# A decoder layer with its folded key and value products: another layout of M and N in HBM, and of the probabilities in SBUF

**Profiler page.** One profiled execution on the slowest core, in us unless ns is written; L12 is line 12 of the kernel. 1 busy time (PEld: TensorE's weight loads), 2 busy tenths in 40 slices (PEclk: granted clock), 3 DMA queues, 4 the chain that ended last, 5 costly groups with the idle time before them and its releaser, 6 DMA issues.

```text
span 1390.4 us, 27743 instructions
## 1 busy us (share of the span) xinstructions
PE 1336.3 (96%) x11656; PEld 667.7 (48%) x11656; DVE 1029.1 (74%) x1572; ACT 865.9 (62%) x904; POOL 619.4 (45%) x334
## 2 busy tenths in 40 slices
PE   7889999899999999999999999999999999999989
PEld 5662112377742233377662233268772223258737
DVE  1368999778768878777867878877868888967621
ACT  4539998733458888832448888843338888853310
POOL 1108988500148777700128877810107876920010
PEclk9999999999999999999999999999999999999989
DMA  6740000000220000010040000010040000000020
GB/s 173 240 156 1 2 1 1 2 1 0 67 73 2 2 2 17 2 46 1 0 139 1 2 2 16 2 47 0 1 138 2 2 2 17 2 17 1 1 65 31
DMA packets 38569, 44.48 MB, mean 32 GB/s; under 512 B 5633, under 2 KB 35545, under 8 KB 38425
## 3 DMA queue, kind: packets, MB, share of 16 engines
q1 hardware_dynamic: 38425, 42.48, 9.5%
HBM read 28.18 MB, written 14.29 MB: 31 GB/s over the span
## 4 chain that ended last, share of the span: by engine, by line
PE 80%; POOL 6%; DVE 5%; ACT 4%; issue 4%; DMA 1%; ACTq 0%; SPq 0%; POOLq 0%; DVEq 0%
PE PS L1314 14%; PE PS L1331 11%; PE PS L1440 10%; PE PS L1403 9%; PE PS L1253 8%; PE PS L1280 8%; POOL arena_t L423 4%; PE PS L1191 4%; PE PS L1426 2%; PE PS L1235 2%; ACT arena_t L541 2%; PE PS L1327 2%; PE PS L1220 2%; PE PS L1200 2%; POOL arena_w L415 2%
## 5 line engine op out<-in xcount | busy, mean ns | idle before, releaser
L423 POOL TENSOR_TENSOR arena_t<-arena_t 128x1024 f32<-128x1024 f32 x256 | 556.4, 2179 | 293.7 <-DVE arena_t L902 291.6
L549 ACT ACTIVATE arena_t<-arena_t 128x2048 f32<-128x2048 f32 x256 | 487.9, 1909 | 1.2 <-POOL arena_t L423 0.7
L902 DVE TENSOR_SCALAR arena_t<-PS 128x1024 f32<-128x1024 f32 x256 | 311.3, 1216 | 17.2 <-PE PS L1314 17.1
L1314 PE MATMUL PS<-kq 18*64 18x512 f32 (+1 forms) x4032 | 286.1, 614 | 21.4 <-ACT arena_t L541 17.0
L541 ACT ACTIVATE arena_t<-PS 128x512 f32<-128x512 f32 (+1 forms) x256 | 181.0, 707 | 125.0 <-PE PS L1314 121.4
L1331 PE MATMUL PS<-arena_t,v_aug 128*32 128x512 f32 x2048 | 252.9, 598 | 2.8 <-ACT arena_t L549 2.8
L900 DVE TENSOR_SCALAR arena_t<-PS 128x512 f32<-128x512 f32 x192 | 131.8, 687 | 86.0 <-PE PS L1314 84.6
L1314 PEld LDWEIGHTS PS<-kq 18*64 18x64 f32 (+1 forms) x4032 | 61.2, 131 | 208.1 <-issue 112.3
L399 POOL MEMSET arena_a<- 128x3328 f32 (+1 forms) x8 | 14.7, 1833 | 308.5 <-PE PS L1440 253.5
L1440 PE MATMUL PS<-arena_m,arena_a 128*128 128x256 f32 (+1 forms) x640 | 144.8, 380 | 0.4
L1403 PE MATMUL PS<-arena_m,x_xT 128*128 128x308 f32 x512 | 141.5, 424 | 2.5 <-DVE arena_t L968 2.5
(11 more groups left out here) (118 smaller groups left out, 1246.5 us busy)
## 6 DMA issues: line engine op xcount, KB each, us to landing
arena_m<-m_cols_dram SPq DMA_DIRECT2D x4, 1232.0 KB
arena_m<-n_rows_dram SPq DMA_DIRECT2D x4, 1152.0 KB
arena_w<-in_L_ffn_W_dram SPq DMA_DIRECT2D x4, 1024.0 KB, 8.8
arena_w<-in_L_ffn_W_dram SPq DMA_DIRECT2D x4, 896.0 KB, 4.7
m_cols_dram<-kq SPq DMA_DIRECT2D x4, 616.0 KB, 7.7
n_rows_dram<-kq SPq DMA_DIRECT2D x8, 308.0 KB
m_cols_dram<-arena_t SPq DMA_DIRECT2D x4, 616.0 KB, 8.0
n_rows_dram<-arena_t SPq DMA_DIRECT2D x8, 308.0 KB
```

Of the source, the lines that this page charges most:

```text
L423: pool.tensor_tensor(zt, zt, zt, ALU.mult).then_inc(sem["z_sq_pair"], 1)
L549: act.activation(root[:, q % NBUF, :], root[:, q % NBUF, :], ACT.Sqrt, bias=-1.0).then_inc(sem["rooted"], 1)
L902: dve.tensor_scalar(root[:, q % NBUF, 2 * QW:4 * QW], PS[:, pair_bank(q):pair_bank(q) + 2, :].rearrange("p j q -> p (j q)"), 0.0, 1.0, ALU ...
L1314: mm = pe.matmul(PS[keys:keys + n, bank, :], kT[j * S:j * S + NF, g, kt * P + keys:kt * P + keys + n], qT[j * S:j * S + NF, g, qh * QW:(qh ...
```

**Timings so far.**

| what | value |
|---|---|
| median of 3 runs | 1388.78 us (1387.86 to 1389.5) |
| the profiled execution | 1392.22 us, span 1390.4 us |
| TensorE matmul busy | 1336.3 us, 96% |
| VectorE busy | 1029.1 us, 74% |
| ScalarE busy | 865.9 us, 62% |
| GpSimd busy | 619.4 us, 45% |
| chain that ended last | PE 80%, POOL 6%, DVE 5%, ACT 4%, issue 4%, DMA 1% |
| DMA | 38569 packets, 44.48 MB, under 2 KB 35545, under 8 KB 38425 |

**Task.**

```python
def _L0_xattn_ref(hidden_states, encoder_hidden_states, Wq, Wk, Wv, Wo, bo):
    B, S, D = hidden_states.shape            # 4, 1024, 256
    K = encoder_hidden_states.shape[1]       # 77
    H, Dh = (HEADS, DIM_HEAD)                # 16, 64
    scale = 1.0 / np.sqrt(Dh)
    q = hidden_states @ Wq
    k = encoder_hidden_states @ Wk
    v = encoder_hidden_states @ Wv
...
    scores = jnp.einsum('bhsd,bhkd->bhsk', q, k) * scale
    probs = jax.nn.softmax(scores, axis=-1)
    out = jnp.einsum('bhsk,bhkd->bhsd', probs, v)
    out = out.transpose(0, 2, 1, 3).reshape(B, S, H * Dh)
    out = out @ Wo + bo
    return out
...
x = x + _L0_attn_ref(_layernorm(x, axis=-1), L0_attn_wq, L0_attn_wk, L0_attn_wv, L0_attn_wo)
x = x + _L0_xattn_ref(_layernorm(x, axis=-1), ctx_768, L0_xattn_Wq, L0_xattn_Wk, L0_xattn_Wv, L0_xattn_Wo, L0_xattn_bo)
x = x + _L0_ffn_ref(_layernorm(x, axis=-1), L0_ffn_Wr, L0_ffn_br, L0_ffn_W1, L0_ffn_b1, L0_ffn_W2, L0_ffn_b2)
```

**Change tried.** The tensors in HBM get the shapes of the staged chunks: a chunk of M is stored as 128 rows of 4 x 308 elements, a chunk of N as 77 rows of 4 x 256. Batch b's M is then loaded as eight pieces of 308 columns for each partition. The rows of N, read in order, now stand by group of four heads, then key, then head in the group. The probabilities are written in that order by the subtraction, summed over it, and scaled in it, so that transposes and matmuls pair the same rows as before.

```diff
--- before.py
+++ after.py
@@ -156,8 +156,9 @@
         b1_rows = sb("b1_rows", [FT, P])
         b1_sb = sb("b1_sb", [P, FT])
         b2_sb = sb("b2_sb", [P, C])
-        n_dram = nc.dram_tensor("n_rows_dram", (B, NKEY, C), F32, kind="Internal").ap()
-        m_dram = nc.dram_tensor("m_cols_dram", (B, C, NKEY), F32, kind="Internal").ap()
+
+        n_dram = nc.dram_tensor("n_rows_dram", (B, 4, NK, 4, C), F32, kind="Internal").ap()
+        m_dram = nc.dram_tensor("m_cols_dram", (CT * 4, P, B, 4 * NK), F32, kind="Internal").ap()
 
         PS = ctx.enter_context(nc.psum_tensor("PS", [P, 8, 512], F32))
 
@@ -323,13 +324,12 @@
                 if kind == "n":
                     done_n += 2
                     sp.wait_ge(once["n_out"], done_n)
-                    sp.dma_start(n_dram[i, 4 * part * NK:4 * (part + 1) * NK, :].rearrange("(h k) o -> k h o", h=4),
-                                 n_stage[st]).then_inc(stage_stored[st], 16)
+                    sp.dma_start(n_dram[i, part], n_stage[st]).then_inc(stage_stored[st], 16)
                 else:
                     done_m += 4
                     sp.wait_ge(once["m_out"], done_m)
-                    sp.dma_start(m_dram[:, i * P:(i + 1) * P, 4 * part * NK:4 * (part + 1) * NK].rearrange("b p k -> p b k"),
-                                 m_stage[st].rearrange("p b h k -> p b (h k)")).then_inc(stage_stored[st], 16)
+                    sp.dma_start(m_dram[4 * i + part], m_stage[st].rearrange("p b h k -> p b (h k)")
+                                 ).then_inc(stage_stored[st], 16)
             for st in range(STAGES):
                 sp.wait_ge(stage_stored[st], 16 * stored_in(st, len(CHUNKS)))
 
@@ -344,10 +344,12 @@
                 after(sp, "norm", TH, b)
                 if b:
                     after(sp, "xo", T, b - 1)
-                sp.dma_start(Mb, m_dram[b].rearrange("(c p) k -> p c k", p=P)).then_inc(sem["mn_in"], 16)
-                sp.dma_start(Nb[:, 0:PT - 1, :], n_dram[b, 0:(PT - 1) * P, :]
-                             .rearrange("(i p) o -> p i o", p=P)).then_inc(sem["mn_in"], 16)
-                sp.dma_start(Nb[0:LAST - 1, PT - 1, :], n_dram[b, (PT - 1) * P:NKEY, :]).then_inc(sem["mn_in"], 16)
+                sp.dma_start(Mb.rearrange("p c (t k) -> p (c t) k", t=4), m_dram[:, :, b, :].rearrange("t p k -> p t k")
+                             ).then_inc(sem["mn_in"], 16)
+                n_rows = n_dram[b].rearrange("c k h o -> (c k h) o")
+                sp.dma_start(Nb[:, 0:PT - 1, :], n_rows[0:(PT - 1) * P, :].rearrange("(i p) o -> p i o", p=P)
+                             ).then_inc(sem["mn_in"], 16)
+                sp.dma_start(Nb[0:LAST - 1, PT - 1, :], n_rows[(PT - 1) * P:NKEY, :]).then_inc(sem["mn_in"], 16)
                 sp.dma_start(Nb[LAST - 1:LAST, PT - 1, :], bo.rearrange("(a c) -> a c", a=1)).then_inc(sem["mn_in"], 16)
                 if b:
                     store_out(b - 1, (0, TH, T))
@@ -965,18 +967,22 @@
                     after(dve, "xmax", t + 1, b)
                     if t >= 3:
                         after(dve, "ptr", 3 * (t - 2), b)
-                    dve.tensor_tensor(prob[:, t % 3, 0:NKEY].rearrange("p (c h k) -> p c h k", c=4, h=4), sc(t),
+
+                    dve.tensor_tensor(prob[:, t % 3, 0:NKEY].rearrange("p (c k h) -> p c h k", c=4, h=4), sc(t),
                                       pmax[:, t % 2, :].rearrange("p (c h) -> p c h", c=4)[:, :, :, None]
                                       .to_broadcast([P, 4, 4, NK]), ALU.subtract).then_inc(sem["shifted"], 1)
 
                 def x_sum(t):
                     after(dve, "xexp", t + 1, b)
-                    pr = prob[:, t % 3, 0:NKEY].rearrange("p (h k) -> p h k", h=H)
-                    dve.tensor_reduce(psumr[:, t % 2, :], pr, AX, ALU.add).then_inc(sem["xsum"], 1)
+                    pr = prob[:, t % 3, 0:NKEY].rearrange("p (c k h) -> p c k h", c=4, h=4)
+                    dve.tensor_reduce(psumr[:, t % 2, :].rearrange("p (c h) -> p c h", c=4),
+                                      prob[:, t % 3, 0:NKEY].rearrange("p (c k h) -> p c h k", c=4, h=4),
+                                      AX, ALU.add).then_inc(sem["xsum"], 1)
                     after(dve, "xsum", t + 1, b)
                     dve.reciprocal(pinv[:, t % 2, :], psumr[:, t % 2, :]).then_inc(sem["xinv"], 1)
                     after(dve, "xinv", t + 1, b)
-                    dve.tensor_tensor(pr, pr, pinv[:, t % 2, :, None].to_broadcast([P, H, NK]), ALU.mult
+                    dve.tensor_tensor(pr, pr, pinv[:, t % 2, :].rearrange("p (c h) -> p c h", c=4)[:, :, None, :]
+                                      .to_broadcast([P, 4, NK, 4]), ALU.mult
                                       ).then_inc(sem["xnorm"], 1)
 
                 def x_residual(t):
```

**Outcome.** Change in run time: +3.1%.

| | before | after |
|---|---|---|
| median | 1388.65 us (4 runs, 1387.86 to 1389.5) | 1431.57 us (4 runs, 1430.42 to 1433.24) |
| ratio | | 1.0306 [1.0293, 1.0319] |
| span of the profiled execution | 1390.4 us | 1430.7 us |

A forecast was written before the change was run, and what follows sets the result against it. TensorE was taken to bound the kernel, with 80% of the chain that ends last. 1388.8 - 1.2 (faster stores) = 1387.6, set to 1387.0 us for some chance of a larger gain; range 1380 to 1392 us.

The forecast's parts named there:

- I expect the same duration: Cross-attention: VectorE's subtraction (1.44 us) and sum (1.36 us), now stepping 16 bytes, keep their durations.
- The way to end slower: Cross-attention: 16-byte steps halve VectorE's rate in subtraction and sum, twice a batch, 22 us, giving 1411 us.
- Setup's stores: Setup's M and N stores: descriptors of 4 to 5 KB raise the rate 5%, gaining about 1.2 us.
- TensorE's stall ahead of batch 0's front: Setup: TensorE stands 5.3 us before L1178; with the clock dip, stores hold at most about 7 us.
- The granted clock at 62 to 66 us: Stretch after setup's stall: clock 0.58 instead of 1.00 costs perhaps 2 us; the dip stays.
- M's loads: M's loads get rows of 1.2 KB, start at 85.6 us, are first read near 270 us: no effect.
- N's single-engine store: Setup: contiguous N store runs on one DMA engine, 16 us each, sixteen 250 us, about 1590 us; chance about 4%.

**Why the prediction was wrong.**

It forecast 1387.0 us, no change to speak of, within 1380 to 1392. Measured were 1431.57 us, 43 us more than before.

**The main cause.** VectorE's subtraction now writes the probabilities, and its sum reads them, in steps of 16 bytes, and each pass over 1232 float32 elements takes 2.36 and 2.35 us instead of 1.44 and 1.43. Both stand in a loop between VectorE, ScalarE and TensorE that every tile of cross-attention goes through, so a tile in the middle of a batch takes 11.05 us instead of 9.57. The kernel before with only VectorE's accesses changed took 1432.36 us, the whole loss; the changed kernel with only these accesses put back, and the new layouts of M and N in HBM kept, took 1388.37 us against 1388.36 of before.

**"I expect the same duration" (the step that failed).** The prediction saw that VectorE's subtraction and sum would step 16 bytes, and put the cost of that at nothing, without a reason. The runs show that the distance matters: a step of 16 bytes costs 0.92 us a pass, 0.92/1232 = 0.75 ns an element, for a write (subtraction) and a read (sum) alike, and one of 8 bytes costs nothing (1.44 and 1.43 us in a kernel that lays the probabilities out by two heads instead of four, 1388.25 us in all). The Trainium skill, "Advanced Engine Details and Errata", section on SBUF cachelines, says that SBUF has lines of 16 bytes and that an access stream needs at least two hits on each line to run at full rate. The runs agree: with two heads together a line gets two of the 4-byte elements in turn, with four heads together one. The line as the mechanism is the skill's; the runs show a cost at 16 bytes and none at 8, and 12 bytes was not tried.

**The way to end slower: named rightly, priced at half.** The prediction did name this as the strongest way to end slower, and gave it 22 us: 1.44 and 1.36 us of extra time, twice a batch, at the first and last tile, where it put VectorE on the chain. Three things in this were off. A pass grew by less, 0.92 us and not 1.4. The reading of the chain was off too: in the whole chain of before the sum stands once, in the first tile of batch 0 (1.36 us of its 1.43), and the subtraction twice in batch 0 and once, late, in each other batch. But the count was the larger error: nearly all tiles pay, not two in eight, whether VectorE was on the chain there or not. A loop that is off the chain is free only up to its slack. Before, in the middle of a batch, the loop took 11.05 - 1.84 = 9.21 us, an estimate, against 9.57 that TensorE needed for a tile: 0.36 us of slack against 1.84 us added. Of the seven intervals between a batch's eight maxima, the three in the middle grew by these 1.5 us, the first two and the last by 1.45 to 1.80, and one, which was longer than the loop already, did not grow: 37.2 us in four batches. The stretches between the batches gave 5.6 us more, together the 42.8 us by which the 32 maxima, first to last, were drawn apart. VectorE's busy share hides all this, 74% before and 76% after: what counted was its latency in the loop. The run with the subtraction alone made fast again confirms the loop: the tile took 10.12 us, one pass less, and the kernel 1406.88.

**Setup's stores: a rate that rises, a time that doesn't move.** The prediction gave 1.2 us of gain to stores with rows of 4 to 5 KB, from a rate 5% higher. The rate over the DMA share rose by more, by 15% at 38 to 42 us (from 320 to 368 GB/s) and by 9% at 42 to 46 us (from 294/0.87 = 338 to 303/0.82 = 370). Yet no gain can be seen in the total: the HBM layouts alone gave 0.9997 times the time of before, with an interval of 0.9986 to 1.0008, so a gain of 1.2 us is neither shown nor excluded, and one over 2 us is excluded. TensorE's stall ahead of batch 0's front, 5.3 us in the profile before and 1.1 us in the one after, looks like a gain of the change. But it was 3.3 us with the new HBM layouts alone, and 1.2 us with the old ones and the new VectorE accesses, where the first tile of cross-attention began 2.8 us earlier than in the profile before. The granted clock at 62 to 66 us goes with it: 0.58 before, 0.95 with the new HBM layouts alone, and 1.00 in the other two. The prediction took the stall of a single profile for what the kernel always has, and the execution profiled was a long one, 1392.22 us against a median of 1388.36 in 19. What makes the stall long or short stays open.

**M's loads and N's single-engine store.** That M is loaded in rows of 1.2 KB costs nothing that can be seen, as forecast: with the HBM layouts alone changed the kernel took 1388.37 us against 1388.36. The prediction's smaller risk was that the store of a chunk of N, now one contiguous block, would fall on one DMA engine. It did not: in the profile after, the sixteen stores were issued from 37.0 to 71.6 us, and the load of N, which waits for all of them, was issued at 81.6 us, where one engine was estimated at 250 us for them. (The time of 1590 us given for this case adds 200 us to the kernel, without a word on the other 50.)

**What to carry to other kernels.**

When a change lets VectorE write or read float32 in SBUF with a new step, price the step before anything else: here 16 bytes cost 64% more time, in a write and in a read alike, and 8 bytes nothing. Then ask for the loop that the instruction stands in, and compare the loop's latency with the period of the engine that sets the pace; the difference, here 0.36 us a tile in the middle of a batch, is all that may be added for free. Where a layout must interleave, interleave two float32 (three were not tried), so that the pass steps 8 bytes. Or, where the other operand is in PSUM, go through in the order of the SBUF layout and put the long step on the PSUM side.

**What the runs showed of the hardware.**

- A subtraction of 1232 float32 a partition from PSUM to SBUF took 1442 ns with a write step of 4 bytes, 1444 ns with 8, and 2364 ns with 16. A sum that reads SBUF took 1428, 1429 and 2349 ns at the same steps.
- The same subtraction with a step of 308 bytes in its PSUM operand and contiguous writes took 1442 ns: VectorE read PSUM with a long step at no cost.
- Stores in rows of 4 to 5 KB moved 363 to 375 GB/s per full DMA share at 38 to 46 us, in three profiles with the new layouts; in rows of 1.0 to 1.2 KB it was 320 to 346, in two with the old ones.
